# FFN of a decoder layer: one gelu over two experts' hidden units, 1024 columns of a pair of PSUM banks

**Profiler page.** One profiled execution on the slowest core, in us unless ns is written; L12 is line 12 of the kernel. 1 busy time (PEld: TensorE's weight loads), 2 busy tenths in 40 slices (PEclk: granted clock), 3 DMA queues, 4 the chain that ended last, 5 costly groups with the idle time before them and its releaser, 6 DMA issues. The chain is left out here.

```text
span 1938.0 us, 41426 instructions
## 1 busy us (share of the span) xinstructions
PE 1711.8 (88%) x11552; PEld 906.6 (47%) x11552; DVE 1382.9 (71%) x3092; ACT 1348.3 (70%) x2996; POOL 389.7 (20%) x309
## 2 busy tenths in 40 slices
PE   3899999999579999999999998389999999999997
PEld 2666666666335555666565655222322323232222
DVE  6899999898667888888888887436546364554633
ACT  2676676777545666666666664379888889888885
POOL 1112112112010000000000000133343433333333
PEclk8999999999889999999999999599999999999999
DMA  7111111111122333223332232345554645545553
GB/s 234 42 42 50 42 43 50 41 45 50 49 55 55 81 73 63 54 54 74 71 72 54 54 65 44 72 124 133 128 122 115 139 116 133 128 119 126 114 142 71
DMA packets 149139, 161.73 MB, mean 83 GB/s; under 512 B 22579, under 2 KB 97731, under 8 KB 149062
## 3 DMA queue, kind: packets, MB, share of 16 engines
q1 hardware_dynamic: 147910, 158.81, 34.6%
q10 hardware_dynamic: 1152, 2.10, 0.3%
HBM read 100.00 MB, written 18.89 MB: 61 GB/s over the span
## 5 line engine op out<-in xcount | busy, mean ns | idle before, releaser
L1619 ACT ACTIVATE p_act_out<-p_ps_u 128x512 f32<-128x512 f32 x1024 | 519.6, 611 | 72.2 <-PE p_ps_u L1710 70.9
L1497 DVE SCALAR_TENSOR_TENSOR p_pr<-p_ps_e,p_b2c,p_gb 128x512 f32<-128x512 f32 x256 | 189.1, 749 | 321.6 <-PE p_ps_e L1718 242.8
L464 ACT ACTIVATE p_prob<-p_ps_s,p_nmax 128x256 f32<-128x256 f32 x512 | 202.8, 472 | 135.8 <-DVE p_nmax L322 132.9
L1710 PE MATMUL p_ps_u<-p_hx,p_w 99*128 99x512 f16 x1024 | 279.8, 386 | 18.5 <-ACT p_act_out L1619 8.3
L1718 PE MATMUL p_ps_e<-p_act_out,p_w 128*32 128x512 f32 x2048 | 275.7, 611 | 21.4 <-DVE p_pr L1497 20.9
L986 ACT ACTIVATE p_prob<-p_ps_s,p_nmax 128x512 f32<-128x512 f32 x256 | 175.4, 685 | 157.1 <-DVE p_nmax L845 156.2
L1388 POOL TENSOR_TENSOR p_half<-p_pr 128x1024 f32<-128x1024 f32 x64 | 151.3, 2363 | 378.2 <-DVE p_pr L1497 374.1
L842 DVE TENSOR_REDUCE p_smax<-p_ps_s 128x1 f32<-128x512 f32 x256 | 175.9, 687 | 46.6 <-PE p_ps_s L1090 46.5
L1710 PEld LDWEIGHTS p_ps_u<-p_hx,p_w 99*128 99x128 f16 x1024 | 91.3, 98 | 237.6 <-ACT p_act_out L1619 161.8
L319 DVE TENSOR_REDUCE p_smax<-p_ps_s 128x2 f32<-128x512 f32 x256 | 175.0, 684 | 4.9 <-PE p_ps_s L571 4.8
L1102 PE MATMUL p_ps_t<-ident,p_prob 128*128 128x128 f32 x1024 | 156.1, 276 | 21.8 <-DVE p_prob L854 19.4
(11 more groups left out here) (181 smaller groups left out, 2845.8 us busy)
## 6 DMA issues: line engine op xcount, KB each, us to landing
p_gb<-gates_t SPq DMA_DIRECT2D x256, 256.0 KB, 5.6
p_ks<-p_kp SPq DMA_DIRECT2D x128, 256.0 KB, 3.6
qk_parts<-p_parts SPq DMA_DIRECT2D x64, 128.0 KB, 1.7
p_qs<-p_qp SPq DMA_DIRECT2D x128, 64.0 KB, 2.9
p_qs<-qk_parts SPq DMA_DIRECT2D x96, 64.0 KB, 1.9
p_ks<-qk_parts SPq DMA_DIRECT2D x192, 32.0 KB, 1.8
p_hx<-h_parts SPq DMA_DIRECT2D x192, 32.0 KB, 2.0
X<-in_x_dram SPq DMA_DIRECT2D x4, 1024.0 KB, 10.5
```

The source lines that it names most:

```text
L464: nc.scalar.activation(prob[:, u % 2, qt, hh, :], ps_s[qt][:, hh * S:(hh + 1) * S], ACT.Exp, scale=S_SCALE, bias=nmax[:, u % 2, qt, hh:hh + 1]
L1497: nc.vector.scalar_tensor_tensor(pr[:, h % 2, g, :], ps_e[n % 2][:], b2c[:, g:g + 1], gb[:, h % 2, g, :], ALU.add, ALU.mult).then_inc(pr_r ...
L1619: nc.scalar.activation(act_out[:, i % 8, :], ps_u[i % 4][:], ACT.Gelu, scale=1.0 / (H_SCALE * W_SCALE)).then_inc(gelu_done.sem, 1)
L1710: pe.matmul(ps_u[i % 4][:], w1[:, e, :], hx[:, h, :], start=True, stop=True).then_inc(u_ps.sem, 1)
```

**Old kernel.**

| what | value |
|---|---|
| time, median of 3 runs | 1941.54 us (1941.03 to 1945.84) |
| span of the profiled execution | 1938.0 us |
| PE matmul busy | 1711.8 us (88%) |
| DVE busy | 1382.9 us (71%) |
| ACT busy | 1348.3 us (70%) |
| gelu (L1619), 1024 instructions | 519.6 us busy, 72.2 us idle before |
| gelu's idle time put down to `up` (L1710) | 70.9 us |

**Reference program.**

```python
def _L0_ffn_ref(x, Wm, bm, expert_emb, W1, b1, W2, b2, Wo, bo):
    ...
    h = x @ Wm + bm
    t = h.reshape(bs * L_ * H, HD)                   # HD = 32
    w = jax.nn.softmax(t @ expert_emb, axis=-1)      # E = 16
    topw, topi = jax.lax.top_k(w, K)                 # K = 2
    hmid = jax.nn.gelu(jnp.einsum('td,edi->tei', t, W1) + b1, approximate=False)   # I = 128
    eo = jnp.einsum('tei,eio->teo', hmid, W2) + b2
    sel = jnp.take_along_axis(eo, topi[:, :, None], axis=1)
    comb = (sel * topw[:, :, None]).sum(axis=1)
    return comb.reshape(bs, L_, d) @ Wo + bo
```

**Change tried.** Four PSUM tensors of one bank become two of two banks. Two `up` matmuls fill the two banks of a pair, and only the second increments the semaphore; one gelu instruction reads 1024 columns and writes two slots of `act_out`. The counts of the semaphores are halved.

```diff
-        ps_u = [env.psum(f"u{i}") for i in range(4)]
+        ps_u = [env.psum(f"u{i}", 2) for i in range(2)]
...
-        gelu_done = env.sem("gelu_done", 4)
+        gelu_done = env.sem("gelu_done", 2)
...
             def gelu(c, i):
-                act.wait_ge(u_ps.sem, u_ps.at(HIDDEN * c + i + 1))
+
+                act.wait_ge(u_ps.sem, u_ps.at(HIDDEN // 2 * c + i // 2 + 1))
                 act.wait_ge(e_ps.sem, e_ps.at(GROUPS * c + i // 4 - 1))
-                nc.scalar.activation(act_out[:, i % 8, :], ps_u[i % 4][:], ACT.Gelu,
+                nc.scalar.activation(act_out[:, i % 8:i % 8 + 2, :], ps_u[i // 2 % 2][:], ACT.Gelu,
                                      scale=1.0 / (H_SCALE * W_SCALE)).then_inc(gelu_done.sem, 1)
...
-                    for i in range(4 * n, 4 * n + 4):
+                    for i in range(4 * n, 4 * n + 4, 2):
                         gelu(c, i)
...
-                pe.wait_ge(gelu_done.sem, gelu_done.at(HIDDEN * c + i - 3))
-                pe.matmul(ps_u[i % 4][:], w1[:, e, :], hx[:, h, :], start=True, stop=True).then_inc(u_ps.sem, 1)
+                if i % 2 == 0:
+                    pe.wait_ge(gelu_done.sem, gelu_done.at(HIDDEN // 2 * c + i // 2 - 1))
+                ins = pe.matmul(ps_u[i // 2 % 2][:, i % 2, :], w1[:, e, :], hx[:, h, :], start=True, stop=True)
+                if i % 2 == 1:
+                    ins.then_inc(u_ps.sem, 1)
...
             def down(c, n):
...
-                pe.wait_ge(gelu_done.sem, gelu_done.at(HIDDEN * c + 4 * n + 4))
+                pe.wait_ge(gelu_done.sem, gelu_done.at(HIDDEN // 2 * c + 2 * n + 2))
```

**Effect.** Run time stayed within half a per cent, up by 0.44%.

| | before | after |
|---|---|---|
| time, median of 5 runs each, side by side | 1943.41 us | 1952.31 us |
| ratio after to before, 95% interval | | 1.0044 (1.0030 to 1.0057) |
| span of the profiled execution | 1938.0 us | 1950.7 us |
| gelu: busy and idle before, together | 591.8 us | 592.7 us |

The account below looks back on a forecast made before the run. The prediction took TensorE, gate DMAs and VectorE as the main bound, ScalarE only in plain groups. About 60 of these would lose 0 to 3.5 us, restarts slightly more, against a possible 8 us gain: no clear change, 1943 us, range 1932 to 1956.

Parts of the forecast that it names:

- Groups with a projection cannot gain: FFN groups carrying a projection: TensorE needs 1.00 + 0.63 + 0.86 = 2.49 us and ScalarE idles, so no gain.
- That ScalarE sets the pace in plain groups, and 60 of them at 1.83 us could give back 8 us: Plain groups: ScalarE paces them at 1.96 us; if shorter pairs give 1.83 us, 60 groups save 8 us.
- twelve gelus without a gap: Plain groups: twelve gelus back to back take 6.01 us, read as 0.491 us each, 1.96 us a group for ScalarE.
- the way to 1934 us: Strongest way to the other side: 60 plain groups at 1.83 us give 1934 us; faster was given chance 0.25.
- A pair takes 0.917 us: ScalarE's gelu: 512 more columns cost 0.426 us, so a pair takes 0.917 us instead of 0.982 us.
- The group time becomes the mean of TensorE's loop and ScalarE's work, 1.97 to 2.02 us: Plain groups with two pairs of banks: about the mean, 0 to 0.06 us worse than 1.96 us.
- the 2.1 to 2.2 us estimated: TensorE's loop after a group's last gelu: two ups, down, two ups, with handovers, before ScalarE's next group.
- the pace of 1.83 us: ScalarE's work for a plain group with wide gelus: 1.83 us, instead of 1.96 us before.
- 60 such groups, 0 to 3.5 us; 1943 us is the likeliest: About 60 plain groups on the chain, most in the last chunk, lose 0 to 3.5 us; 1943 us forecast.
- The range to 1956 us: Whole kernel: forecast range 1932 to 1956 us around 1943 us; small losses at restarts after a stall come on top.
- The chance of a slowdown: Whole kernel: slower was given 0.32, same 0.43, faster 0.25.

**Why the prediction came out right, and which of its steps did not hold.**

**The main cause.** The handover by pairs costs more than the wide instruction saves. ScalarE may start a pair only after both up matmuls, and TensorE may refill it only after the whole gelu. With that handover and two 512-column gelus per pair, so without the wide instruction, the kernel took 1.0062 times the time of before (1.0035 to 1.0089); with the wide instruction 1.0044. On the kernel before, with its four separate banks, asking only that ScalarE wait for both ups gave 1.0031, asking only that TensorE wait for both gelus 1.0038. In the traces two plain groups went from 3.93 to 4.17 us; this and the waits like it make 4.1 us in the seven chunks before the last and 2.5 us in the last one, 6.6 us of the 8.5 us.

**"Groups with a projection cannot gain": right.** TensorE needs 2.49 us in such a group, and the gelus of successive projection groups still follow each other at that pace after the change. There the faster gelu only lengthens ScalarE's gap.

**That ScalarE sets the pace in plain groups, and 60 of them at 1.83 us could give back 8 us: wrong.** The prediction took twelve gelus without a gap for ScalarE's own pace. In the long run of plain groups in the last chunk the chain of waits before goes through TensorE alone, 0.97 us of `up` and 0.99 us of `down`, 1.96 us a group; ScalarE by itself starts gelus 0.48 us apart, 1.92 us a group. So such a group could hardly fall below 1.96 us with any handover, and the way to 1934 us was closed there.

**"A pair takes 0.917 us": right.** Two wide gelus back to back take 1.94 us and one 1.025 us, so the second adds 0.915 us. The 0.982 us that it was held against is, in the last chunk, TensorE's pace; two narrow gelus at ScalarE's own pace take 0.96 us, so each instruction that falls away saves ScalarE about 0.04 us. The Trainium skill (Perfetto Trace Analysis, Optimizing Scalar/DVE Operations) says that larger operations can improve throughput if the engine is saturated. The trace agrees: ScalarE's gelus took 23 us less, and as ScalarE did not set the pace of the plain groups, the kernel as a whole gained nothing.

**"The group time becomes the mean of TensorE's loop and ScalarE's work, 1.97 to 2.02 us": right in form, one term mis-sized.** The loop from the end of a group's last gelu to the start of the next group measured 2.22 us, against the 2.1 to 2.2 us estimated. The other term is not the pace of 1.83 us. The banks come free only when the last gelu has ended, so it is the time from the first gelu's start to the last one's end, 1.95 us. The mean is 2.085 us, 0.12 us worse than before, where at most 0.06 us was forecast.

The same sum holds for the kernel with two narrow gelus per pair under the coarse handover: four of them take 3 x 0.491 + 0.61 = 2.08 us from start to end, and with 2.22 us that is 4.30 us for two groups, as measured.

**"60 such groups, 0 to 3.5 us; 1943 us is the likeliest": too small.** With 0.12 us, 60 groups give 7 us, near the 6.6 us that the traces show between the same landmarks; that agreement is arithmetic, not a count of groups. Nor did most of it lie in the last chunk, as the prediction had it: 2.5 us did, and 0.6 us in each of the other seven. The range to 1956 us held the measured 1952.31 us, but the terms that the prediction puts a figure on reach only 1943 + 3.5 = 1946.5 us; that the rest of the range covered it was luck. The chance of a slowdown was put at 0.32 and "no change" at 0.43; a loop that is worked out from first start to last end would have spoken for the slowdown.

**Not foreseen: TensorE's clock.** In three chunks the wait for the gates left TensorE idle for 1.8 to 2.0 us and the following matmuls ran at a granted clock of 0.50, 1.73 to 1.93 us instead of 1.06 us for eight. The Trainium skill (TensorE: Matmul & The Clock Gate, The HAM clock gate) says that the clock follows how busy TensorE has lately been. The trace agrees in the two levels, 0.50 and 1.00, and in that each of these drops followed an idle stretch; but 2.18 us idle in another chunk was followed by none. With six extra matmuls ahead of the wait the clock stayed up in two of these chunks, which became 1.5 to 1.7 us shorter, while others became longer, and the kernel's ratio to before stayed at 1.0043. How much of the 8.5 us belongs to it stays open; the kernel before had one such drop too, in its last chunk. It is not needed for the sign: with only the refill made coarse there was no such drop in the middle chunks, and the kernel was 0.38% slower; with the changed handover and narrow gelus none of these waits was followed by a drop in the middle chunks, and the kernel was the slowest of all.

**What to carry to other kernels.**

Merging two instructions also merges what they hand over: count the loop from the end of the merged instruction through the other engine to its next start, and add the full time of the work in hand, first start to last end, not its pace. With two buffers, two groups take that sum as soon as it is longer than either engine's own work for two groups: 4.17 us against 3.93 us here. And see first which engine sets the pace. A row of ScalarE without a gap was TensorE's pace handed on; the chain of waits told them apart, and where it names only the other engine, a faster instruction wins nothing.

**What the runs showed of the hardware that was not expected.**

- A wait can cost more than the idle time that it shows. With either half of the handover coarse, the gelu after every second group started 0.15 us later, and 0.05 us of that was idle time: before, each gelu had started 0.10 to 0.13 us ahead of the end of the last one, so the first part of the wait only takes this overlap away.
- An idle stretch of TensorE of 1.8 to 2.0 us was followed by a granted clock of 0.50 in some chunks (1.93 us for eight down matmuls instead of 1.06 us); in one chunk 2.18 us idle was followed by 1.06 us for the same eight, and with the changed handover and narrow gelus four idle stretches of 1.86 to 2.22 us were followed by 1.06 or 1.07 us. The length of that one stretch alone does not tell whether the clock falls.
